# Keys of one attention computed already transposed for two context tiles, and small steps of the linear attention moved between engines

### Which function is being tuned?

```python
# first attention, linear; tokens normalised ahead of it
q = softmax(split_heads(Wq @ ln(x)), over a head's channels) * scale
k = softmax(split_heads(Wk @ ctx), over positions);  v = split_heads(Wv @ ctx)
out = Wout @ ((k v^T) q) + b_out
x = x + (out - mean(out)) * rsqrt(var(out) + 1e-5) * g      # over 64 channels
# third attention ("2"): keys RMS-normed per head
k2 = rmsnorm(ctx @ Wk2) * k_norm_w;   v2 = ctx @ Wv2
# fourth attention ("3"): keys and values with biases
k3 = ctx @ Wk3 + bk3;                 v3 = ctx @ Wv3 + bv3
```

### What does the change do?

Keys 3 are computed once per two tiles with the weights as the stationary operand, so they come out with the channels in the partitions; their copy to SBUF and their transposes are gone, and their store is one of 1 MB per two tiles. The weight blocks are loaded in another order. In the linear stage the mean's scaling is folded into the subtraction, the variance's scaling runs on GpSimd, and the normalising of the tokens on ScalarE. In the tails of attentions 2 and 3 the last maximum and shift are split and put around an accumulation.

```diff
+        LOADED = (0, 1, 2, 3, 6, 7, 4, 5)
+        FIRST_BANK = ({"k2": 0, "v2": 2, "v3": 4}, {"k3": 0, "k2": 4, "v2": 0, "v3": 2})
...
 # SyncE, per tile
-                for layer in range(2):
...
-                    sp.dma_start(c.kT[n][:, :, bass.ts(t, P)], kts[:, layer, :, :]).then_inc(s[f"kst{n}"], 16)
-                    if not later(t) and layer == 0:
-                        sp.wait_ge(s["lut_out"], 16)
-                        sp.dma_start(w1, ins["x"][:, 8:12, :]).then_inc(s["x_in"], 16)
+                sp.wait_ge(s["v2"], t * 2 + 2)
+                sp.dma_start(c.v[2][:, :, t, :], vsb[:, 0, :, :]).then_inc(s["vst2"], 16)
+                if u:
+                    sp.wait_ge(s["k3"], t * 2 + 2)
+                    sp.dma_start(c.kT[3][:, :, bass.ds((t - 1) * P, 2 * P)], kts3[:, :, :]).then_inc(s["kst3"], 16)
...
+                sp.wait_ge(s["kt2"], t * 2 + 2)
+                sp.dma_start(c.kT[2][:, :, bass.ts(t, P)], kts[:, :, :]).then_inc(s["kst2"], 16)
+                if not later(t):
+                    sp.wait_ge(s["lut_out"], 16)
+                    sp.dma_start(w1, ins["x"][:, 8:12, :]).then_inc(s["x_in"], 16)
...
 # VectorE
-            def keys3_copied(t):
...
             def keys3_out(t):
-                wait(dve, "kst3", t * 16)
-                for i in range(2):
-                    dve.wait_ge(s["tr3"], t * 2 + i + 1)
...
+                wait(dve, "kst3", (t - 1) * 8)
+                for i in range(4):
+                    dve.wait_ge(s["mm"], t * 8 - 2 + i + 1)
+                    nc.vector.tensor_tensor(kts3[:, 2 * i:2 * i + 2, :],
+                                            bank_of("k3", 1, i)[:, :].rearrange("p (h m) -> p h m", h=2),
+                                            bk[:, 2 * i:2 * i + 2].unsqueeze(2).to_broadcast([P, 2, 2 * P]),
+                                            ALU.add).then_inc(s["k3"], 1)
...
 # TensorE
+            def keys3(i, free, count):
+                wait(pe, free, count)
+                for half in range(2):
+                    head = 2 * KVW + HD * (2 * i + half)
+                    for k in range(KC):
+                        for j, (b, a) in enumerate(((w_hi, ct_hi), (w_lo, ct_hi), (w_hi, ct_lo))):
+                            mm = nc.tensor.matmul(bank_of("k3", 1, i)[:, 2 * P * half:2 * P * half + 2 * P],
+                                                  b[:, k, head:head + HD], a[:, :, k, :],
+                                                  start=k == 0 and j == 0, stop=k == KC - 1 and j == 2)
+                mm.then_inc(s["mm"], 1)
...
                 pe.wait_ge(s["ct_lo"], t + 1)
+                if u:
+                    if isinstance(t, int) and t == 1:
+                        pe.wait_ge(s["w_lo"], BLOCKS)
+                    for i in range(2):
+                        keys3(i, "k2", evicted(i))
+                    for i in range(2):
+                        keys3(2 + i, "v2", evicted(i))
                 for i in range(2):
-                    product(t, u, i, "k2", before(i))
+                    product("k2", t, u, i, i, "v3" if u else "v2", evicted(i))
                 for i in range(2):
-                    product(t, u, 2 + i, "v3", before(i))
+                    product("v2", t, u, i, 2 + i, "k3" if u else "v3", evicted(i))
                 for i in range(2):
-                    product(t, u, 4 + i, "k3", before(i))
+                    product("v3", t, u, i, 6 + i, "k3" if u else "k2", evicted(i) + 2 * u)
                 for i in range(2):
-                    transposes(0, i, "k2", now(i), "kt3", before(i))
-                for i in range(2):
-                    product(t, u, 6 + i, "v2", now(i))
-                for i in range(2):
-                    transposes(1, i, "k3", now(i), "kt2", now(i))
+                    transposes(t, i)
...
 # linear stage, GpSimd
+                nc.gpsimd.tensor_scalar(negm[:, u:u + 1], mv[:, u, 0:1], -1.0, None, ALU.mult).then_inc(s["negm"], 1)
...
+                nc.gpsimd.tensor_tensor(nmr[:, u:u + 1], negm[:, u:u + 1], rstd[:, u:u + 1], ALU.mult).then_inc(s["nmr"], 1)
...
             def scaled(t):
+                c.wait_alone("pool", pool, s["vsum"], t + 1)
+                nc.gpsimd.tensor_scalar(cvar[:, :], cvar[:, :], 1.0 / S, EPS, ALU.mult, ALU.add).then_inc(s["veps2"], 1)
...
 # linear stage, VectorE
-                nc.vector.tensor_scalar(cmean[:, :], cmean[:, :], 1.0 / S, None, ALU.mult).then_inc(s["cmean"], 1)
-                dve.wait_ge(s["cmean"], t + 1)
-                nc.vector.tensor_tensor(dev[:, :, :], yt, per_channel(cmean), ALU.subtract).then_inc(s["dev"], 1)
+                nc.vector.scalar_tensor_tensor(dev[:, :, :], per_channel(cmean), -1.0 / S, yt, ALU.mult, ALU.add)\
+                  .then_inc(s["dev"], 1)
...
-                nc.vector.tensor_scalar(cvar[:, :], cvar[:, :], 1.0 / S, EPS, ALU.mult, ALU.add).then_inc(s["veps2"], 1)
...
-                    if j == 3 and there(t + 2):
-                        normed(t + 2, u)
...
 # linear stage, ScalarE
+            def normed(t, u):
+                act.wait_ge(s["nmr"], t + 1)
+                act.wait_ge(s["xs_lo"], t * 2)
+                nc.scalar.activation(xln[:, :], c.X[:, t, :], ACT.Identity, bias=nmr[:, u:u + 1], scale=rstd[:, u:u + 1])\
+                  .then_inc(s["xln"], 1)
...
+                    if j == 3 and there(t + 2):
+                        normed(t + 2, u)
```

More of the change, by code:

```diff
@@ L110, in stage_context @@
                       "w_in3 w_in4 w_in5 w_hi w_lo row_in ct_in0 ct_in1 ct_hi ct_lo mm kss kvar krs k2 k3 v2 v3 "
-                      "tr2 tr3 kt2 kt3 kst2 kst3 vst2 vst3 kqw x_in")
+                      "tr2 kt2 kst2 kst3 vst2 vst3 kqw x_in")
     def wait(eng, name, count):
@@ L128, in stage_context, with bank_of, products @@
         ct_hi, ct_lo = sb("ct_hi", [P, 2, KC, P], F32R), sb("ct_lo", [P, 2, KC, P], F32R)
-        ksb = sb("ksb", [P, 2, KVH, HD])
+        ksb = sb("ksb", [P, KVH, HD])
         kss, kvar, krs = (sb(x, [P, KVH]) for x in ("kss", "kvar", "krs"))
-        kts, vsb = sb("kts", [P, 2, KVH, P]), sb("vsb", [P, 2, KVH, HD])
-        w_raw = [x[:, :, :, :].rearrange("p (a n) h m -> p (a n h m)", a=2).rearrange("p (k m) -> p k m", k=KC)
-                 for x in (kts, vsb)] + [tiles_of_x(i) for i in range(4)]
+        kts, kts3, vsb = sb("kts", [P, KVH, P]), sb("kts3", [P, KVH, 2 * P]), sb("vsb", [P, 2, KVH, HD])
+        w_raw = [kts3[:, :, :].rearrange("p h m -> p (h m)").rearrange("p (k m) -> p k m", k=KC),
+                 vsb[:, :, :, :].rearrange("p (a n) h m -> p (a n h m)", a=2).rearrange("p (k m) -> p k m", k=KC)] \
+            + [tiles_of_x(i) for i in range(4)]
         PLACE = (0, 1, 2, 3, 4, 5, 2, 3)
+        LOADED = (0, 1, 2, 3, 6, 7, 4, 5)
         bank = [ctx.enter_context(nc.psum_tensor(f"kv_bank{i}", [P, 512], F32)) for i in range(6)]
         trp = [ctx.enter_context(nc.psum_tensor(f"kv_tr{i}", [P, 4, P], F32)) for i in range(2)]
-        BANK_OF = (0, 1, 2, 3, 4, 5, 2, 3)
+        FIRST_BANK = ({"k2": 0, "v2": 2, "v3": 4}, {"k3": 0, "k2": 4, "v2": 0, "v3": 2})
+        PRODUCTS = {"k2": 0, "v2": 2, "v3": 4}
         block = ctx.enter_context(nc.Block())
-        four = lambda x, layer, i: x[:, layer, 4 * i:4 * i + 4, :]
+        four = lambda x, i: x[:, 4 * i:4 * i + 4, :]
+        def bank_of(name, u, i):
+            return bank[FIRST_BANK[u][name] + i]
+        def products(name, t, u, i):
+            return t * 8 + 2 * u + PRODUCTS[name] + i + 1
         by_head = lambda x: x[:, :].rearrange("p (h m) -> p h m", h=4)
@@ L163, in _ @@
                     sp.wait_ge(s["w_lo"], PLACE[i] + 1)
-                sp.dma_start(w_raw[PLACE[i]], ins["wkv"][:, :, HALF * i:HALF * i + HALF]).then_inc(s[f"w_in{PLACE[i]}"], 16)
+                sp.dma_start(w_raw[PLACE[i]], ins["wkv"][:, :, HALF * LOADED[i]:HALF * LOADED[i] + HALF]).then_inc(s[f"w_in{PLACE[i]}"], 16)
                 if i == 1:
@@ L183, in tile @@
                         sp.dma_start(tiles_of_x(x), ins["x"][:, 4 * x:4 * x + 4, :]).then_inc(s["x_in"], 16)
-                for layer in range(2):
[L185 to L188, removed]
-                    sp.dma_start(c.kT[n][:, :, bass.ts(t, P)], kts[:, layer, :, :]).then_inc(s[f"kst{n}"], 16)
-                    if not later(t) and layer == 0:
-                        sp.wait_ge(s["lut_out"], 16)
-                        sp.dma_start(w1, ins["x"][:, 8:12, :]).then_inc(s["x_in"], 16)
+                sp.wait_ge(s["v2"], t * 2 + 2)
[3 more added lines that the diff above has]
+                    sp.dma_start(c.kT[3][:, :, bass.ds((t - 1) * P, 2 * P)], kts3[:, :, :]).then_inc(s["kst3"], 16)
+                sp.wait_ge(s["v3"], t * 2 + 2)
+                sp.dma_start(c.v[3][:, :, t, :], vsb[:, 1, :, :]).then_inc(s["vst3"], 16)
+                sp.wait_ge(s["kt2"], t * 2 + 2)
[3 more added lines that the diff above has]
+                    sp.dma_start(w1, ins["x"][:, 8:12, :]).then_inc(s["x_in"], 16)
             tile(0, 0, None)
```

(123 more changed lines are left out.)

### What does the profiler show before the change?

How to read it: one execution, slowest core, us unless ns; L and a number is a source line. 1 busy time by engine, 2 the same in 40 slices (tenths; PEclk the granted TensorE clock), 3 DMA queues, 4 the chain that set the end, 5 groups by cost and what they waited for, 6 DMA issues and landing times. The chain is left out here.

```text
span 3251.5 us, 53455 instructions
## 1 busy us (share of the span) xinstructions
PE 2998.6 (92%) x18640; PEld 2388.0 (73%) x18640; DVE 1956.3 (60%) x3264; ACT 1340.2 (41%) x3568; POOL 1127.4 (35%) x1039
## 2 busy tenths in 40 slices
PE   8999968988867769999999999988999999999978
PEld 6888835555546648888888888767788888888866
DVE  5545389999836556555665656565555455545555
ACT  3222257777744234444444444322333333333333
POOL 0234235555512123333334333344412221222124
PEclk9999979999988979999999999989999999999988
DMA  5333421001020011111111111001111111111101
GB/s 183 98 103 94 145 66 30 22 26 29 13 101 27 1 49 56 43 44 45 43 56 43 49 43 40 17 10 46 43 59 43 57 38 59 48 48 45 36 18 53
DMA packets 171173, 168.20 MB, mean 52 GB/s; under 512 B 10864, under 2 KB 142576, under 8 KB 164512
## 3 DMA queue, kind: packets, MB, share of 16 engines
q1 hardware_dynamic: 170432, 165.80, 16.9%
q10 hardware_dynamic: 608, 0.53, 0.1%
HBM read 127.50 MB, written 38.80 MB: 51 GB/s over the span
## 5 line engine op out<-in xcount | busy, mean ns | idle before, releaser
L912 DVE TENSOR_TENSOR X<-X,at_ps_wo 128x512 f32<-128x512 f32 x128 | 88.0, 688 | 304.0 <-PE at_ps_wo L760 303.9
L671 POOL TENSOR_TENSOR at_prob<-at_prob,at_rc 128x1024 f32<-128x1024 f32 x32 | 61.0, 1905 | 593.4 <-DVE at_rc L926 593.4
L1465 DVE TENSOR_TENSOR at_q_tok<-at_ps_q,at_rr 128x512 f32<-128x512 f32 x128 | 88.2, 689 | 253.2 <-POOL at_rr L1184 253.0
L1352 ACT ACTIVATE at_q_tok<-at_ps_q 128x128 f32<-128x128 f32 x512 | 134.5, 278 | 221.2 <-PE at_ps_q L1228 220.5
L1228 PE MATMUL at_ps_q<-at_wq_hi,at_xt_hi 128*128 128x512 f32 x512 | 214.4, 419 | 10.8 <-DVE at_xt_lo L1505 9.5
L428 PE MATMUL kv_bank<-kv_w_hi,kv_ct_hi 128*128 128x512 f32 x512 | 206.7, 404 | 16.1 <-DVE kv_w_lo L262 16.1
L2685 POOL TENSOR_TENSOR lin_q<-lin_q,lin_qrcp 128x512 f32<-128x512 f32 x128 | 143.9, 1124 | 221.0 <-DVE lin_qrcp L2757 218.6
L1281 PE MATMUL at_ps_wo<-at_wo_hi,at_ot_hi 128*128 128x512 f32 x512 | 211.4, 413 | 6.2 <-DVE X L1461 5.9
L715 PE MATMUL at_ps_q<-at_xt_hi,at_wq_hi 128*128 128x512 f32 x512 | 212.7, 416 | 1.4 <-DVE at_xt_lo L945 1.4
L760 PE MATMUL at_ps_wo<-at_wo_hi,at_ot_hi 128*128 128x512 f32 x512 | 200.6, 392 | 7.5 <-DVE X L912 5.9
L428 PE MATMUL kv_bank<-kv_w_hi,kv_ct_lo 128*128 128x512 f32 x512 | 203.7, 398 | 0.0
(11 more groups left out here) (356 smaller groups left out, 8317.1 us busy)
## 6 DMA issues: line engine op xcount, KB each, us to landing
at_v_raw<-v_scratch SPq DMA_DIRECT2D x256, 128.0 KB, 3.1
v_scratch<-kv_vsb SPq DMA_DIRECT2D x32, 512.0 KB, 3.6
kT_scratch<-kv_kts SPq DMA_DIRECT2D x32, 512.0 KB, 4.1
at_wq_raw<-wq_dram SPq DMA_DIRECT2D x16, 1024.0 KB, 5.2
at_k<-kT_scratch SPq DMA_DIRECT2D x64, 256.0 KB, 2.8
at_wo_raw<-wo_dram SPq DMA_DIRECT2D x16, 1024.0 KB, 5.7
lin_ctx<-ctx_dram SPq DMA_DIRECT2D x30, 256.0 KB, 4.1
X<-wkv_dram SPq DMA_DIRECT2D x6, 1024.0 KB, 10.8
```

The source lines that it names most:

```text
L671: nc.gpsimd.tensor_tensor(half, half, over_keys(rc[:, :]), ALU.mult).then_inc(s["prob"], 1)
L912: nc.vector.tensor_tensor(tile, tile, wo_ps[:, :], ALU.add).then_inc(s["xacc"], 1)
L1352: nc.scalar.activation(q_tok[:, t % 2, h, :], q_ps[t % 2][:, h, :], ACT.Square, accum_out=ssq[:, t % 2, h:h + 1])\
L1465: nc.vector.tensor_tensor(q_tok[:, t % 2, :, :], q_ps[t % 2][:, :, :], rr[:, t % 2, :].unsqueeze(2).to_broadcast([P, GROUP, HD]), ALU.mult)\
```

### How fast was the old version?

| what | value |
|---|---|
| device time, median of three runs | 3253.36 us |
| profiled execution: time, span | 3253.25 us, 3251.5 us |
| busy over the span: TensorE, VectorE, ScalarE, GpSimd | 92%, 60%, 41%, 35% |
| context stage, 60 to 330 us: TensorE, VectorE, ScalarE, GpSimd busy | 270.00, 138.25, 60.03, 91.78 us |
| linear stage, 639.8 to 700.1 us (two tiles): the same | 54.25, 56.05, 43.76, 31.65 us |
| there, TensorE waiting for VectorE (`lin_q`) | 5.4 us, 2 times |
| seventh and eighth low part of the weights on VectorE | together 34.00 to 38.49 us |
| last load of x in the context stage (1 MB): issue to landing | 6.9 us |
| last key stores (512 KB): issue to landing, median | 4.1 us |
| weight load of the context matmuls, median | 188 ns |

### What did the forecast say?

TensorE was taken to bound the context stage and a VectorE loop the linear stage. Sum: 3253 - 8 (context) - 18 (linear) - 1 (softmax tails) = 3226 us, range 3213 to 3240.

### What happened to the run time?

The kernel now needs 0.97% more time.

The changed kernel took 3281.62 us (median of four runs, 3279.64 to 3287.33) where the kernel before took 3252.74 us beside it: a ratio of 1.0097, 95% interval 1.0085 to 1.0109 (the two medians alone give 1.0089). The change made the kernel slower by 29 us. The profiled execution has a span of 3280.3 us, 28.8 us more than before.

What follows compares the result with a forecast made beforehand.

Steps and rivals of the forecast that it cites:

- the two touched stages: Context stage, bound by TensorE, 8 us net gain; linear stage, bound by a VectorE loop, 18 us gain.
- the softmax tails: Reordered ends of the softmax in two attentions, claimed to give perhaps 1 us.
- The context stage: TensorE never pauses there; one transpose group fewer per tile, 16 x 0.89 = 14 us saved, net 8 us.
- the edges: Start and end of the context stage, claimed to take back about 3 us each.
- The half-width matmuls: Keys of attention 3 as twice as many matmuls of half width, 0.115 us against 0.23, priced at nothing.
- The last load of x: Context stage's end: 1 MB load issued behind the last key store, 6.9 us against 4.1, about 3 us lost.
- the start of tile 1: Context stage: needs all eight weight blocks and its context, about 39.2 us against 42.9 before; about 3 us lost.
- The linear stage: VectorE hardly rests in its loop; it loses about 1.4 us per tile, at most 23 us, counted as 18.
- Three VectorE steps: Linear stage: two small scalings and the normalising, 0.56 + 0.57 + 0.50 us recorded, about 1.4 us per tile, leave VectorE.
- The strongest way to slower: Weight loads not hidden behind 0.115 us matmuls: 1,536 at 0.07 us more, 112 us, about 3338 us; slower 0.03.

### Why was the prediction wrong?

**The main cause.** The prediction was 3226 us and the kernel took 3281.62 us. It lost 59 us in the loop of attention 3, whose TensorE program the change does not touch: the longer context stage moved that loop against the 16 KB blocks in which TensorE's code is loaded. Each of the six branches back then waited 7.3 to 8.1 us, and nine packets of code were fetched per turn, three of them during the wait. With 64 idle instructions put ahead of TensorE's program, and all of the changed work kept, the stalls were gone and the kernel took 3224.7 us beside 3245.82 us for the kernel before (ratio 0.9925); with 256 the stalls were there again. The kernel before, with 225 such instructions and nothing of the change, got such stalls too: attention 3 took 884.7 us instead of 831.8. That the place of the code decides is shown by these three shifts. That the loop touches one block more is an inference from the size of a packet, since no trace shows the place of code.

**The step that failed.** The prediction summed the two touched stages and took everything behind them as unchanged, apart from 1 us for the softmax tails. The missing term was +59 us, in the loop of attention 3. A hint stood in the trace of before: its instruction queue moved 95 packets in all, and the loop of attention 3, over a thousand instructions long, ran its later turns without any. That the place of that code in the program might decide this was not asked.

**The context stage: right in kind, too large.** The prediction took 14 us of transposes off TensorE and gave 6 us back at the edges, 8 net. The stage ended 5.1 us earlier. The transposes left as said. The half-width matmuls were priced at nothing and cost 0.121 us instead of 0.117: 11.60 us for the keys of two tiles where 48 matmuls of 512 columns, at 0.2342 us each, would take 11.24. That is 0.36 us per pair of tiles, 2.9 us in eight pairs. The last load of x, now issued last (400.24 us), holds the next stage back: that stage began 9.35 us after the last transposes started, and 6.0 us after them before, 3.3 us lost where 3 were forecast. What is left, about 3 us, is what was forecast for the start of tile 1.

**The linear stage: a little too small.** Three VectorE steps worth 1.4 us per tile were to leave; 18 us were counted of 23 possible (16 times 1.4 is 22.4), because VectorE also waits for TensorE at other points of the tile. The stage became 22.1 us shorter. By its ScalarE bias step, its tiles took (916.8 - 489.2) / 15 = 28.51 us before and (889.6 - 483.2) / 15 = 27.09 us after, 1.4 us less. TensorE kept waiting for VectorE in the changed kernel (6.3 us in the two tiles or so between 610.0 and 670.3 us), so the limit had not moved.

**The softmax tails** were too small to judge: from the linear stage's end to attention 3 the difference is 0.7 us in all. In attention 3 the last reciprocal comes 3.8 us sooner behind the one before it, but from that one to the end of the span the changed program took 152.6 us, and 150.8 and 154.0 us with 64 and 256 idle instructions ahead of it, a spread that hides a gain of 1 us.

That the touched stages came out at 27 us, as summed, is partly luck: the context stage gained 3 us less than forecast and the linear stage 4 us more.

**The strongest way to slower** named weight loads that would not hide behind the half-width matmuls: 0.07 us more for each of 1,536, 112 us, and 3338 us in all. The count was wrong. There are 96 such matmuls for two tiles, 768 in all, so the same price gives 54 us and about 3280 us, almost the measured time. That is a coincidence: the spacing measured is 0.121 us, 0.004 us more for each and not 0.07, and with these matmuls in place and 64 idle instructions ahead of them the kernel took 3224.7 us.

### What carries over to other kernels?

A change that adds or removes instructions on an engine also moves every later loop of that engine. For a long hardware loop, compare the packets of the instruction queue per turn before and after, and look at the loop's first instruction for a wait that nothing in the profile ends. Where such a loop just fits, try a padding of a fraction of a block before judging the change: here 64 idle instructions turned a ratio of 1.0097 into 0.9925. Place padding where the engine idles anyway, and keep it small, since an increment took about 0.16 us (40.4 us for 256).

### What did the runs show of the hardware?

- A loop of TensorE that is held without any fetch in one place needs nine packets of 16 KB in every turn in another: 95 packets in the whole kernel before, 150 in the changed one. At the places measured, a branch back cost the changed kernel 9.9 us (59.2 us over six) or nothing.
- Shifts of 64 and of 256 instructions act differently on the same kernel (828.1 and 885.9 us in attention 3), so the place within a block decides. With a shift of 256 taken as none, and seen from where the loop begins in the kernel before, it stalls 18 and 31 instructions ahead of that place and does not stall there or 46 behind it. At which place in between it tips over was not measured.
- A stall of about 8 us also costs clock: granted 0.50 of full speed (1.2 GHz) for the first 3.6 us behind it and 0.83 on average for the next 8, where TensorE ran at 1.00 before the stall.
